# Five schedule changes in a routed-expert transformer kernel, with the row statistics of attention's output made on ScalarE

## The chip, the cores and the metric

The kernel runs on one core of one Trainium2 chip. The metric is the time of one execution on the device in microseconds, as the median of several runs. The engines are TensorE (PE in the profile, its weight loads PEld), VectorE (DVE), ScalarE (ACT), GpSimd (POOL) and SyncE (SP), which issues most transfers.

## What is computed

`x` has 16 batches of 512 tokens of 128 values (8192 tokens). The block is a macaron: a feed-forward layer with routed experts, attention, and the same feed-forward layer again.

```python
def _layernorm(x, axis=-1, eps=1e-05):
    m = jnp.mean(x, axis=axis, keepdims=True)
    v = jnp.var(x, axis=axis, keepdims=True)
    return (x - m) / jnp.sqrt(v + eps)
...
x = x + 0.5 * ffn(_layernorm(x))      # 8 experts, top 2 of them, and a shared expert
x = x + attn(_layernorm(x))           # 16 heads of 8, relative positions, softmax over 512 keys, Wo and bo
x = x + 0.5 * ffn(_layernorm(x))
```

The feed-forward layer normalizes its input a second time (with `ln_gamma` and `ln_beta`), computes 8 router logits, picks the two largest, and adds the two gated expert outputs to the shared expert's output.

## The kernel before

The residual stream `XR` (called `residual` in the profile) stays in SBUF for the whole program: 64 groups of 128 tokens, `JT` = 4 groups in a batch. All engines run programs of their own and meet at semaphores only. There are four parts after one another, each a block that all engines enter and leave together.

1. `route` (f1): first layer's routing and experts. GpSimd scatters rows to DRAM, sorted by expert, and the experts' results back to token order, in indirect transfers of 128 rows. The change does not touch it.
2. `combine`: per batch, VectorE adds the two gated expert results to `XR` (L1083, eight scalar_tensor_tensor), makes statistics (L1090, L1094) and later transposes a V tile (L1098); GpSimd makes the reciprocal roots (L1065 to L1070); ScalarE normalizes (L1116) and empties Q, K and V (L1125).
3. `attention`: 1024 score tiles (`n`), 64 for each batch (`NQ`), taken in pairs `U`. One tile is 8 queries times 16 heads on 128 partitions by 512 keys. For each pair, GpSimd expands the queries into masked weights (L1431, L1433; `NS` = 4 pairs of buffers, so it waits for the scores of four pairs back), TensorE makes the scores (L1495, L1507), VectorE the negative maxima (L1843), ScalarE the exponentials with row sums (L1958), VectorE transposes the pair before (L1640), and TensorE multiplies by the values in four pieces for every 16 tiles (L1472). TensorE issues the key products of tile n+2 before the last products of tile n, so it needs the expansion of a pair one pair early.
   Between the tiles, work on the batch that is finished is put in at fixed tiles: each engine's loop asks `due(n, AT_X)`, which names the batch, if any, whose step X falls on tile n. The steps are: project through Wo on TensorE and copy (AT_O 28), add to `XR` on GpSimd (AT_ADD 38), statistics and aggregation on VectorE (AT_STATS 38, AT_AGGR 40), `root` on GpSimd (AT_ROOT 50: variance, mean, power, shift), normalize and copy rows on ScalarE (48 to 52), transpose back on TensorE (AT_TURN 54), logits (58), and for each pair of batches the top-2 choice, the ranks, the places and 16 scatters (AT_SEND 96, one in every 2 tiles). GpSimd also adds the bias `bo` to a batch's `XR` (L1441), at tile 32 of the next batch.
   After the last tile the same block runs the second layer's experts: 71 tiles of 256 rows. Per tile TensorE transposes (L1546), makes gate and up (L1561 to L1563) and down (L1574), ScalarE the Silu (L1941, L1942) and copies of weights (L1933), VectorE casts, products and the copy of the result (L1800 to L1819), and GpSimd scatters each result in two indirect transfers (L1407). The last batch's projection, statistics (VectorE, after tile 4), normalization and routing are put between the first of these tiles, and its 16 scatters (L1400) stand in GpSimd's queue between result 9 and result 10.
4. `finish`: for each batch, two loads of expert results, GpSimd multiplies one by its gate (L2061) and adds it (L2063), VectorE adds the other (L2071); ScalarE normalizes (L2098), TensorE transposes (L2116) and makes the shared expert (L2121, L2122, L2127), ScalarE empties the transpose (L2106) and takes Silu (L2108), VectorE multiplies (L2076) and adds (L2081), SyncE stores (L2053). `psgate` and `psup` have one buffer each, and SyncE issues the loads of batch s+1 behind the store of batch s-2.

## Time and profile before

| what | value |
|---|---|
| median of 3 runs | 2342.0 us (2339.04 to 2348.95) |
| the profiled execution | 2354.61 us |
| its span | 2352.8 us |
| mean granted TensorE clock | 0.954 |

The span runs from the first to the last instruction that the profile shows; the execution's own time is 1.8 us more. The profile's busy shares are averages over parts with different limits, so the parts have to be read one by one: `combine` from 525 to 605 us, attention's tiles from 619 to 1899, the second experts from 1905 to 2258, `finish` from 2261 to the end. An instruction's reported time overlaps with that of its neighbour by about 0.1 us, so lengths of sequences are taken from start to start.

### The profile page before, as it was taken

The page shows a single profiled execution, that of the slowest core. Times are in us where ns is not written, and L with a number is a line of the kernel's source. Part 1 is how long each engine was busy: PE and PEld are TensorE (multiplying, and loading weights), DVE is VectorE, ACT ScalarE, POOL GpSimd, SP SyncE. Part 2 cuts the span into 40 slices and gives each one's busy share as a digit, 9 for nine tenths or more (in the row PEclk, how much of TensorE's full clock was granted, in tenths as well). Part 3 has the DMA queues.
Part 4 walks back from the last instruction along what each step waited for, and adds up shares of the span by engine and source line. Part 5 has one row for each costly group of instructions (what it writes and reads, how often), then busy time and mean ns, then how long its engine had stood idle before and what let it go on. Part 6 is the DMA issues. An engine that isn't in the chain of part 4 may idle for free. (4 is left out here: it accounts for less than half of the span.)

```text
span 2352.8 us, 64120 instructions
## 1 busy us (share of the span) xinstructions
PE 2075.8 (88%) x22864; PEld 1247.6 (53%) x22865; DVE 1833.1 (78%) x3826; ACT 1358.2 (58%) x3317; POOL 1345.5 (57%) x1961
## 2 busy tenths in 40 slices
PE   7555989977899999999999999999999987598966
PEld 4345988873344444444444444444444467588844
DVE  6553656658699999999999999999999965365544
ACT  4333444438666676666666666666676654254444
POOL 3665444443355558667676586585675743544444
PEclk8777999989999999999999999999999998699989
DMA  5223342227510112021111101120110041122134
GB/s 157 71 68 91 94 143 61 63 75 241 153 34 2 33 33 46 7 40 45 23 25 39 33 20 33 34 51 2 41 44 29 30 147 45 61 75 61 53 90 142
DMA packets 161413, 149.01 MB, mean 63 GB/s; under 512 B 51602, under 2 KB 135698, under 8 KB 160594
## 3 DMA queue, kind: packets, MB, share of 16 engines
q1 hardware_dynamic: 141984, 109.36, 17.9%
q0 software_dynamic: 17280, 35.56, 4.5%
q8 instruction: 163, 2.67, 0.5%
q14 instruction: 112, 0.92, 0.1%
q10 hardware_dynamic: 1874, 0.51, 0.1%
HBM read 86.76 MB, written 62.55 MB: 63 GB/s over the span
## 5 line engine op out<-in xcount | busy, mean ns | idle before, releaser
L1507 PE MATMUL ps_scores<-c_relw,arena_stats 64*64 64x512 f32 x4096 | 959.2, 599 | 0.0
L1958 ACT ACTIVATE arena_probs<-ps_scores,neg_max 128x512 f32<-128x512 f32 x1024 | 697.8, 684 | 407.4 <-DVE neg_max L1843 399.9
L1843 DVE TENSOR_REDUCE neg_max<-ps_scores 128x1 f32<-128x512 f32 x1024 | 654.2, 665 | 40.0 <-PE ps_scores L1507 36.1
L1495 PE MATMUL ps_scores<-arena_rows,arena_stats 64*64 64x512 f32 x2048 | 485.0, 599 | 17.2 <-POOL arena_stats L1433 11.7
L1495 PE MATMUL ps_scores<-c_batch,arena_stats 64*64 64x512 f32 x2048 | 476.7, 598 | 5.6 <-POOL arena_stats L1433 2.6
L1507 PEld LDWEIGHTS ps_scores<-c_relw,arena_stats 64*64 64x64 f32 x4096 | 276.4, 132 | 249.0 <-issue 189.2
L1640 DVE STREAM_TRANSPOSE arena_weights<-arena_probs 128x1024 f32<-128x1024 f32 x256 | 313.9, 1226 | 1.7 <-ACT arena_probs L1958 1.7
L1640 DVE STREAM_TRANSPOSE arena_results<-arena_probs 128x1024 f32<-128x1024 f32 x256 | 314.0, 1227 | 0.0
L1431 POOL TENSOR_TENSOR arena_stats<-c_batch,c_mask 128x128 f32<-128x128 f32 x256 | 122.0, 477 | 232.5 <-PE ps_scores L1507 232.2
L1407 POOL DMA_INDIRECT expert_out<-arena_results,f2x_to x142 | 141.3, 995 | 145.0 <-issue 142.6
L1431 POOL TENSOR_TENSOR arena_stats<-arena_rows,c_mask 128x128 f32<-128x128 f32 x256 | 123.5, 482 | 167.4 <-PE ps_scores L1507 164.4
L1958 ACT ACTIVATION_READ_ACCUMULATOR arena_probs<-ps_scores,neg_max 128x1 f32 x1024 | 199.9, 195 | 0.0
L1495 PEld LDWEIGHTS ps_scores<-arena_rows,arena_stats 64*64 64x64 f32 x2048 | 131.2, 132 | 125.0 <-issue 86.4
L1495 PEld LDWEIGHTS ps_scores<-c_batch,arena_stats 64*64 64x64 f32 x2048 | 136.6, 132 | 108.8 <-issue 88.9
L1365 POOL TENSOR_TENSOR row_recip<-row_sum,minus_one 128x16 f32<-128x16 f32 x64 | 186.6, 2915 | 8.3 <-ACT arena_probs L1958 8.3
L386 POOL DMA_INDIRECT dispatched<-f1d_n,f1d_idx x128 | 126.1, 985 | 93.7 <-DVE f1d_idx L534 57.0
L392 POOL DMA_INDIRECT expert_out<-f1d_n,f1x_to x94 | 92.6, 986 | 101.6 <-issue 101.6
L1574 PE MATMUL ps_values<-c_batch,arena_results 128*128 x852 | 113.3, 284 | 34.9 <-DVE arena_results L1811 32.4
L958 PE MATMUL f1d_bank<-f_Wd,f1d_act 128*128 x852 | 111.7, 282 | 29.3 <-DVE f1d_n L642 18.0
L1817 DVE TENSOR_TENSOR arena_results<-ps_scores,arena_results 128x512 f32<-128x512 f32 x71 | 48.9, 689 | 111.3 <-ACT arena_results L1941 98.9
L650 DVE TENSOR_TENSOR f1d_act<-f1d_bank,f1d_act 128x512 f32<-128x512 f32 x71 | 48.7, 686 | 111.1 <-ACT f1d_act L834 104.0
L1561 PE MATMUL ps_scores<-f2x_Xh,f2x_Th 128*128 128x256 f32 x426 | 128.2, 301 | 7.9 <-issue 7.1
(321 smaller groups left out, 4372.1 us busy)
## 6 DMA issues: line engine op xcount, KB each, us to landing
qkv_record<-f1c_rec SPq DMA_DIRECT2D x16, 768.0 KB, 3.9
c_batch<-dispatched SPq DMA_DIRECT2D x71, 129.0 KB
arena_rows<-dispatched SPq DMA_DIRECT2D x71, 129.0 KB
c_Os<-expert_out SPq DMA_DIRECT2D x32, 256.0 KB, 3.7
c_batch<-qkv_record SPq DMA_DIRECT2D x32, 256.0 KB
arena_rows<-qkv_record SPq DMA_DIRECT2D x32, 256.0 KB
f1c_Y<-expert_out SPq DMA_DIRECT2D x16, 256.0 KB, 4.3
f2c_Y<-expert_out SPq DMA_DIRECT2D x16, 256.0 KB, 3.4
```

What stands on the lines that cost most here:

```text
L386: pool.indirect_dma_start(xd, bass.IndirectOffsetOnAxis(idx[:, k, t:t + 1], 0), n0[k][s % NR][:, j, :], None).then_inc(s_sc[s % 4], 16)
L958: m = nc.tensor.matmul(xY[:, g, :], xh[q][:, k, g * P:(g + 1) * P], w, start=k == 0 and g == 0, stop=k == FC - 1 and g == NS - 1, skip_gro ...
L1365: tt(rr[:, G % 2, :], rs[:, G % 2, :], minus[:], ALU.pow).then_inc(s_rr, 1)
L1407: pool.indirect_dma_start(yd, bass.IndirectOffsetOnAxis(to[y][:, g:g + 1], 0), Ys[y][:, g, :], None).then_inc(s_st[q], 16)
L1431: tt(SK[u % NS], qk, mk, ALU.mult).then_inc(s_ex, 1)
L1495: m = nc.tensor.matmul(out, SK[n // 2 % NS][p, h, :, :].rearrange("p h a -> p (h a)"), KT[q][p, h, :], start=True, stop=False)
L1507: m = nc.tensor.matmul(out, SR[n // 2 % NS][p, h, :, :].rearrange("p h a -> p (h a)"), R[p, w0:w0 + L], start=False, stop=True)
L1561: nc.tensor.matmul(dst, wh, Xh[q][:], start=True, stop=False)
L1574: m = nc.tensor.matmul(xY[:, g, :], xh[q][:, k, g * P:(g + 1) * P], w, start=k == 0 and g == 0, stop=k == FC - 1 and g == NG2 - 1, skip_gr ...
L1640: nc.vector.transpose(PT[G % 2][:, :, 2 * pair:2 * pair + 2, :, :].rearrange("p r i h a -> p r (i h a)"), Pr[U % NPAIR].rearrange("p i (r ...
L1843: reduce_max(nmx[U % NPAIR][:, n % 2:n % 2 + 1], psS[U % NPAIR][n % 2][:], AX, negate=True).then_inc(s_mx, 1)
L1958: nc.scalar.activation(Pr[s][:, n % 2, :], psS[s][n % 2][:], ACT.Exp, bias=nmx[s][:, n % 2:n % 2 + 1], accum_out=rs[:, G % 2, tt:tt + 1]). ...
```

## The change

1. GpSimd adds the output bias in `combine`, behind each batch's normalization, in place of tile 32 in attention.
2. The projection and the transposition back are split: one of the four 128-token products behind each of four tiles, in place of four behind one.
3. The 16 scatters of a pair of batches are 4 tiles apart in place of 2 (but for batches 12 and 13).
4. In the second experts, result n from 10 on is scattered only when TensorE has finished the gate and up products of tile n+12, the distance shrinking by one for every 6 results, down to n+2.
5. In `finish`, gate and up have two PSUM buffers each, and ScalarE takes the Silu of a batch one step later.
6. The statistics of attention's output: ScalarE sums each of the four groups (a Copy with accumulated output, tiles 37, 39, 41, 43), GpSimd makes the negative mean (tile 46), ScalarE squares the differences with accumulation (tiles 45 to 51), and GpSimd makes the root (tile 54). The steps behind move by 3 to 6 tiles. For the last batch all eight ScalarE instructions stand behind expert tile 4.

```diff
-AT_O, AT_ADD, AT_STATS, AT_AGGR, AT_ROOT, AT_ROWS, AT_COPY = 28, 38, 38, 40, 50, 48, 52
-AT_TURN, AT_LOGITS, AT_TOP, AT_EXP, AT_PICK, AT_RANK, AT_PLACE, AT_SEND = 54, 58, 62, 63, 64, 82, 86, 96
+AT_O, AT_ADD, AT_SUM, AT_MEAN, AT_SQUARE, AT_ROOT, AT_ROWS, AT_COPY = 30, 38, 37, 46, 45, 54, 53, 57
+AT_TURN, AT_LOGITS, AT_TOP, AT_EXP, AT_PICK, AT_RANK, AT_PLACE, AT_SEND = 60, 63, 66, 67, 68, 86, 90, 96
...
+                if s.on(-2, NB):
+                    wait(pool, (s_C, JT * s.n(-1)))
+                    x = XR[:, bass.ds(JT * s.n(-2), JT), :]
+                    nc.gpsimd.tensor_tensor(x, x, K["bob"][:].unsqueeze(1).broadcast_to([P, JT, D]), ALU.add).then_inc(s_bo, 1)
+            run_steps(pool, 0, NB + 2, 4, NB, emit)
...
+            def mean(b):
+                wait(pool, (s_bn, JT * (b + 1)), (s_nr, JT * b))
+                ts(nm[:], total[:], -1.0 / D, 0.0, ALU.mult, ALU.add).then_inc(s_ln, 1)
+
             def root(b):
-                ch = Chain(pool, s_ln, KLN * b)
+                ch = Chain(pool, s_ln, KLN * b + 1)
                 wait(pool, (s_ag, JT * (b + 1)))
-                ch(ts(ve[:], mv[:, tokens(b), 1], 1.0 + LN_EPS, LN_EPS * LN_EPS, ALU.mult, ALU.add))
-                ch(ts(nm[:], mv[:, tokens(b), 0], -1.0, 0.0, ALU.mult, ALU.add))
-                ch.hold(1)
+                ch(ts(ve[:], squares[:], (1.0 + LN_EPS) / D, LN_EPS * LN_EPS, ALU.mult, ALU.add))
+                ch.hold()
...
             def result(n):
                 q, y = n % 4, n % YR
+                if n >= HELD:
+                    pool.wait_ge(x_gu, min(ET, n + 3 + max(0, 10 - (n - HELD) // 6)))
...
                 for x in range(TOPK * JP):
-                    if pair_due(n, AT_SEND + 2 * x) is not None:
-                        send(pair_due(n, AT_SEND + 2 * x), x)
+                    for apart in (2, 4):
+                        p = pair_due(n, AT_SEND + apart * x)
+                        if p is not None and apart == (2 if p == EARLY_B // 2 - 1 else 4):
+                            send(p, x)
...
-                if due(n, AT_O) is not None:
-                    project(due(n, AT_O), range(JT), side)
-                if due(n, AT_TURN) is not None:
-                    turn(due(n, AT_TURN), range(JT), side)
+                for j in range(JT):
+                    at, part = AT_O + j - JT + 1, side[:, j * P:(j + 1) * P]
+                    if due(n, at) is not None:
+                        project(due(n, at), j, part)
+                    at = AT_TURN + j - JT + 1
+                    if due(n, at) is not None:
+                        turn(due(n, at), j, part)
...
-                if due(2 * U, AT_STATS) is not None:
-                    stats(due(2 * U, AT_STATS))
-                if due(2 * U, AT_AGGR) is not None:
-                    aggr(due(2 * U, AT_AGGR))
...
+            def summed(b, j):
+                wait(act, (s_xo, b + 1), (s_ln, KLN * b), (s_ag, JT * b), (s_bn, JT * b + j))
+                nc.scalar.activation(unused[:], XR[:, JT * b + j, :], ACT.Copy, accum_out=total[:, j:j + 1]).then_inc(s_bn, 1)
+
+            def squared(b, j):
+                wait(act, (s_ln, KLN * b + 1), (s_ag, JT * b + j))
+                nc.scalar.activation(unused[:], XR[:, JT * b + j, :], ACT.Square, bias=nm[:, j:j + 1],
+                                     accum_out=squares[:, j:j + 1]).then_inc(s_ag, 1)
...
                 for j in range(JT):
+                    if due(n, AT_SUM + 2 * j) is not None:
+                        summed(due(n, AT_SUM + 2 * j), j)
+                    if due(n, AT_SQUARE + 2 * j) is not None:
+                        squared(due(n, AT_SQUARE + 2 * j), j)
...
-            for s in range(NB):
+            for s in range(NB + 1):
                 if s + 1 < NB:
                     normalize(s + 1)
...
+                if s >= 1:
+                    b = s - 1
+                    wait(act, (s_gu, b + 1), (s_h, b - 1))
+                    nc.scalar.activation(sg[b % 2][:], psG[b % 2][:], ACT.Silu).then_inc(s_sg, 1)
...
-                    wait(pe, (s_nT, b + 1), (s_sg, b), (s_h, b))
+                    wait(pe, (s_nT, b + 1), (s_sg, b - 1), (s_h, b - 1))
```

## Rows read from the trace of the kernel before

**Rows 1.** The page's totals: busy us, share of the span, number of instructions.

```profile
PE 2075.8 (88%) x22864; PEld 1247.6 (53%) x22865; DVE 1833.1 (78%) x3826; ACT 1358.2 (58%) x3317; POOL 1345.5 (57%) x1961
```

**Rows 2.** Windows: us; busy us of PE, PEld, DVE, ACT, POOL; clock; DMA; GB/s.

```profile
525.00:605.00 80.00, 59.09 (x185) 27.17 (x183) 62.70 (x266) 60.42 (x124) 27.98 (x64) 0.96 0.84 252
614.00:1899.00 1285.00, 1255.63 (x17123) 548.56 (x17123) 1242.81 (x1831) 864.14 (x2347) 849.82 (x1423) 1.00 0.15 32
1905.00:2258.00 353.00, 287.14 (x2309) 277.34 (x2301) 191.09 (x556) 160.46 (x304) 161.02 (x165) 0.92 0.23 71
2261.00:2352.80 91.80, 61.99 (x256) 36.59 (x256) 41.99 (x96) 46.15 (x97) 36.95 (x32) 0.91 0.48 136
```

**Rows 3.** DVE timeline in attention: start us, us, instruction, count, idle before.

```profile
1699.48 1.24 DVE L1843 TENSOR_REDUCE neg_max<-ps_scores 128x1 f32<-128x512 f32 x2
...
1707.47 1.24 DVE L1843 TENSOR_REDUCE neg_max<-ps_scores 128x1 f32<-128x512 f32 x2
...
1709.80 1.24 DVE L1843 TENSOR_REDUCE neg_max<-ps_scores 128x1 f32<-128x512 f32 x2
```

**Rows 4.** DVE's waits from 693 to 1886 us: us, times, longest.

```profile
DVE neg_max L1843 <- PE ps_scores L1507: 30.7, 44, 1.0
```

**Rows 5.** ACT timeline, the same pair as the second of rows 3.

```profile
1709.40 0.20 ACT L1958 ACTIVATION_READ_ACCUMULATOR arena_probs<-ps_scores,neg_max 128x1 f32 x1
```

**Rows 6.** Groups by line, 693 to 1886 us: busy us, mean ns.

```profile
L1901 ACT ACTIVATE c_Os<-residual,c_shift,c_rs 128x128 f32<-128x128 f32 x40 | 19.6, 490 | 0.0
...
L1441 POOL TENSOR_TENSOR residual<-residual,c_bob 128x512 f32<-128x512 f32 x15 | 19.1, 1271 | 0.0
```

**Rows 7.** Timeline, POOL, PEld and DVE, around tile 50 of batch 15.

```profile
1871.20 1.04 POOL L1387 TENSOR_TENSOR c_rs<-f_ve,minus_half 128x4 f32<-128x4 f32 x1
...
1872.33 0.20 POOL L1389 TENSOR_TENSOR c_shift<-f_nm,c_rs 128x4 f32<-128x4 f32 x1
...
1873.78 0.49 POOL L1431 TENSOR_TENSOR arena_stats<-arena_rows,c_mask 128x128 f32<-128x128 f32 x1
...
1874.70 0.13 PEld L1495 LDWEIGHTS ps_scores<-arena_rows,arena_stats 64*64 64x64 f32 x1 [1.05 <-POOL arena_stats L1433]
...
1875.89 1.51 DVE L1843 TENSOR_REDUCE neg_max<-ps_scores 128x1 f32<-128x512 f32 x2 [0.78 <-PE ps_scores L1507]
```

**Rows 8.** Timeline, POOL and ACT, in the second experts.

```profile
2010.95 0.96 POOL L1407 DMA_INDIRECT expert_out<-arena_results,f2x_to  x1 [0.30 <-issue]
...
2027.61 0.96 POOL L1407 DMA_INDIRECT expert_out<-arena_results,f2x_to  x1 [0.30 <-issue]
...
2032.69 0.60 ACT L1941 ACTIVATE arena_results<-ps_scores 128x512 f32<-128x512 f32 x1 [18.41 <-remote]
```

**Rows 9.** The end of the second experts: ACT's last Silu, POOL's last scatter.

```profile
2250.17 0.60 ACT L1941 ACTIVATE arena_results<-ps_scores 128x512 f32<-128x512 f32 x1 [4.10 <-PE ps_scores L1563]
...
2256.72 0.96 POOL L1407 DMA_INDIRECT expert_out<-arena_results,f2x_to  x1 [0.31 <-issue]
```

**Rows 10.** DVE timeline in `combine`.

```profile
565.98 0.71 DVE L1098 STREAM_TRANSPOSE f1c_rec<-f1c_Vf 128x512 f32<-128x512 f32 x1 [1.49 <-ACT f1c_Vf L1125]
...
575.80 0.71 DVE L1098 STREAM_TRANSPOSE f1c_rec<-f1c_Vf 128x512 f32<-128x512 f32 x1 [1.48 <-ACT f1c_Vf L1125]
```

**Rows 11.** One line's instructions, L2071: count, ns min/median/max, first and last start.

```profile
L2071 DVE SCALAR_TENSOR_TENSOR residual<-c_Os,f_gate,residual x32: 339/346/1419, 2265.3 to 2333.8; 128x128 f32<-128x128 f32 x32
```

**Rows 12.** Timeline of `finish`, DVE and POOL.

```profile
2300.70 0.69 DVE L2081 SCALAR_TENSOR_TENSOR residual<-f2c_psY,residual 128x512 f32<-128x512 f32 x1 [0.89 <-PE f2c_psY L2127]
...
2305.56 0.69 DVE L2081 SCALAR_TENSOR_TENSOR residual<-f2c_psY,residual 128x512 f32<-128x512 f32 x1 [0.25 <-PE f2c_psY L2127]
...
2306.10 1.04 POOL L2061 TENSOR_TENSOR c_Os<-c_Os,f_gate 128x512 f32<-128x512 f32 x1 [1.96 <-ACT f2c_xn L2098]
...
2308.51 1.14 DVE L2071 SCALAR_TENSOR_TENSOR residual<-c_Os,f_gate,residual 128x128 f32<-128x128 f32 x4 [1.66 <-POOL residual L2063]
```

**Rows 13.** ACT's table loads in the second experts, by form.

```profile
L1941 ACT ACT_TABLE_LOAD x2 | 2.6, 1283 | 0.0
```

97 lines of the change are left out of this document (44 added, 53 removed).

## The prediction

> **What bounds the kernel now.** I read the page's totals first: TensorE looks busiest at 88%, VectorE has 78% [rows 1]. These are averages over unlike parts, so the windows come next: one for each part that the change touches [rows 2]. In attention's tiles (1285 us, more than half of everything) VectorE is busy 1242.8 us and TensorE 1255.6; TensorE's busy time is modelled for pipelined instructions, so this view alone doesn't decide. The VectorE timeline does. A pair of tiles whose neighbours hold nothing else takes 2.33 us from start to start (1707.47 to 1709.80), with no idle time [rows 3]. 512 pairs make 1193 us of the 1285, and VectorE waits for scores only 30.7 us in 1193 us [rows 4]. So in attention every microsecond on VectorE counts, and so does each idle one; ScalarE (864) and GpSimd (850) have room on average [rows 2], but both are links in the loop. In the second experts and in `finish` nobody is saturated, so timelines are read there for what comes late.
>
> **The change part by part.**
>
> *Statistics off VectorE.* Three pairs that hold one batch's statistics and aggregation take 7.99 us (1699.48 to 1707.47) where three bare pairs would take 3 x 2.33 = 6.99 [rows 3]: 1.0 us. It is saved for 15 batches in the tile loop: -15.0 us.
>
> *Statistics on ScalarE.* The trace has no sum or square of 128x128 with accumulation. Nearest: ScalarE's 128x128 with bias and scale, 490 ns [rows 6], and the accumulator's read, 200 ns behind an exponential [rows 5]. With 0.1 us of overlap that is 0.58 us. Below it cannot fall under the 0.49; above I take two such instructions' worth, 1.2. I take 0.58. In a pair that starts at R, ScalarE's last read starts at R+1.93 (1709.40 against 1707.47) and ends at R+2.13; the new instruction runs from about R+2.04 to R+2.62. The next pair's first exponential can't start before its own maximum, about R+3.0 (R+2.33+0.68), so in eight pairs of each batch the work fits with 0.4 us left. ScalarE's time costs nothing by itself.
>
> *Two new waits on GpSimd.* This is what I weigh most. GpSimd expands up to four pairs ahead, so it reaches tile 46 early and stands there until ScalarE's fourth sum, behind tile 43's exponential. Queued behind it are the expansion of tiles 48 and 49 and whatever scatter is due; TensorE waits for that expansion before the last products of tile 46, and VectorE waits for TensorE. Prices: from an expansion's start to TensorE's restart 0.92 us (1873.78 to 1874.70), from there to VectorE's maximum 1.19 (to 1875.89) [rows 7]. The mean: ScalarE ready at R+2.62, 0.09 for the semaphore (as between the end of the power, 1872.24, and the shift, 1872.33), one small operation like the shift 0.20 [rows 7], then 0.92 and 1.19: VectorE can go at R+5.02, where R is the start of pair 42. It wants to at R+4.66, two pairs on. Idle 0.36. The root, behind the square at tile 51: R+2.71, variance 0.20+0.09, power and shift 1.13+0.20 [rows 7], then 0.92 and 1.19: R+6.44 against R+4.66. Idle 1.78. Together 2.14 us per batch, x15 = +32.1 us. In the kernel before, `root` at tile 50 waited for VectorE's aggregation at tile 40, which was long done, so it cost GpSimd time but no such wait. VectorE can't make up idle time, as it is the bound. Bounds: half of that (+16) if TensorE has more in hand than these rows show, and a fifth more (+37).
>
> *Scatters every 4 tiles, products split, bias moved.* These act on the 30.7 us of idle time [rows 4]. Waits such as the 0.78 us at 1875.89 [rows 7] fall in the batches that scatter in every pair: GpSimd needs 0.92 for an expansion and some 1.28 for a scatter, 2.20 of a pair's 2.33, and has a power for each 16 tiles on top [rows 7, 8]. With half the scatters it has room. The other waits sit where TensorE puts four products behind one tile. Taking the bias from tile 32 frees 1.27 us of GpSimd per batch [rows 6], which had no one waiting. I take 28 of the 30.7 away and leave 3 for TensorE's values, turns and logits: -27.7. Bounds 0 and -30.7.
>
> Attention: -15.0 + 32.1 - 27.7 = -10.6 us.
>
> *Bias in `combine`.* The 1.27 us addition [rows 6] follows the shift in GpSimd's order, while VectorE is in its eight additions. VectorE's cycle takes 9.82 us for two batches, with one wait of 1.49 [rows 10]. In `finish` a VectorE operation of the same kind, 0.346 us, took up to 1.419 while GpSimd ran a 128x512 addition [rows 11]: 1.07 us of holding. So each addition may hold VectorE by 1.1 to 1.2; one in two falls into the wait of 1.49, the other moves the cycle. 7 cycles x 1.15 = +8 us; bounds 0 (no overlap) and +16. The Trainium skill ("GPSIMD Engine Reference", Specifications) says that GpSimd's SBUF interfaces are shared with VectorE, with contention where VectorE's instruction has two SBUF inputs; by that rule the 8 us stand, and without any contention the sum would be 8 us lower. The trace agrees with its 1.419 us [rows 11].
>
> *Results held back.* GpSimd issues indirect transfers without a pause: the last batches' 16 scatters of rows up to 2010.95, where the first of fourteen results follows, the last at 2027.61; (2027.61 - 2010.95) / 13 is 1.28 us for each [rows 8], so the burst began near 1990.5. In this stretch the other engines stand nearly still: a Silu at 2032.69 follows 18.41 us of idle time, 4 us after the last issue ends. Whatever TensorE lacks there, it comes back when the issues end. With results 10 to 16 held until later tiles, the burst is 16 long, and 14 x 1.27 = 17.7 us go. Bounds 0 (the stall stays) and -17.7.
> Against it stand two costs. The last batch's eight statistics now stand in ScalarE's queue behind tile 4: 8 x 0.5 us and the mean between, 4.3 us, in place of 1.2 us on VectorE; TensorE waits for ScalarE's next copy: +3. And at the end, results 67 and 68 wait for the last gate and up (about 2250.1, when the last Silu starts), so eight scatters of 1.27 follow it, to 2260.4, where now the last one ends at 2257.7 [rows 9]: +2.8. Second experts: -17.7 + 3 + 2.8 = -11.9 us.
>
> *Two PSUM buffers in `finish`.* A batch takes 4.86 us now (2300.70 to 2305.56), a chain of normalization, transposition, gate and up and Silu, one after another. With two buffers it opens, and what is late next is the load: from VectorE's final addition at 2300.70 over store, load issue and landing to the multiplication at 2306.10, and to VectorE's gated addition at 2308.51 and 1.07 more: 8.88 us for two batches, 4.44 each [rows 12]. TensorE's own work is about 3.6 (61.99 us busy for 16 batches [rows 2], less what ran at the low clock). So 15 x 0.42 = 6.3, and some 2 at the start, where the first Silu no longer holds back a normalization: -8.3. Bounds -3 (some loads land later) and -19 (3.6 each).
>
> **Sum.** -10.6 + 8 - 11.9 - 8.3 = -22.8 us. Made against the profiled execution (span 2352.8 and 1.8 around it, 2354.6) it gives 2331.8; that execution lies 12.6 above the median, and the same difference from the median gives 2319.2.
>
> **The rivals.**
> - *The burst isn't what holds TensorE.* Then the stall stays for its own reasons (the code of tiles 16 to 24, say) and 17.7 come back: 2337. For it: the long idle of ScalarE begins only at 2014.3 (2032.69 - 18.41), some 24 us into the burst. Against: the end of the stall fits the end of the burst.
> - *`finish` runs at TensorE's pace and the bias is free*: 2319 - 10.7 - 8 = 2300. For it: the loads might land sooner than the 4 to 5 us that lie between addition and multiplication [rows 12]; against: SyncE still issues them behind the store.
> - *The old idle times stay* (TensorE's pieces cost as before wherever they are put) and the new waits add: +27.7, 2347.
> - *Slower: ScalarE's new instruction is longer than the gap.* The gap is 0.58 + 0.4. Each 0.1 us of length puts off both new waits of a batch by 0.1 (15 x 0.2 = 3 us), and above 0.98 also moves 8 pairs (15 x 0.8 = 12 us). The break-even of the whole change is near 1.06 us (14 from longer waits, 10 from the pairs); at 1.2 it gives 2319 + 18.6 + 26.4 = 2364. For it: no row times it. Against: both parts of it have rows [rows 5, 6].
> - *Square needs a table of its own.* Then each of the 60 squares between exponentials brings two loads of 1283 ns [rows 13]: +154 us, 2473. The Trainium skill ("ScalarE: Activation LUTs", Table sets: the hidden batching unit) says that functions come in named sets and that relu, copy, identity and abs are in every one; Square is not in that list. No run here shows a Square. I think it as cheap a function as those.
>
> **How the numbers follow.** Chances: forecast 0.57, the burst 0.15, the faster one 0.12, idle times stay 0.06, long instruction 0.07, table 0.03. The likeliest gives 2319, its own range is 2305 to 2330. The range for 8 in 10 takes in the faster rival and the burst rival, 2298 to 2342. Within 0.5% (what a measurement of this kernel can tell from no change) means 2330.3 to 2353.7. Faster: 0.57 + 0.12 + 0.03 of the burst rival's = 0.72. Same: 0.12 of it and 0.05 of the staying idle times = 0.17. Slower: 0.07 + 0.03 + 0.01 = 0.11.
>
> **What would show it.** In attention: no statistics on VectorE; GpSimd idle before the mean and before the variance, with ScalarE as releaser; VectorE idle about 0.3 and 1.7 us twice per batch, before tiles 46 and 54, and hardly elsewhere; ScalarE's square with its read 0.58 us; no table load between tiles. In `combine`: the two-batch cycle near 11 us. In the second experts: one burst of 16 issues, a stall of about 18 us less. In `finish`: 4.4 us per batch, with GpSimd's multiplication waiting for loads. The prediction falls if the two new waits cost 3.7 us per batch in place of 2.1, which alone eats the gain (15 x 1.6 = 24), or if the stall stays.

## The result and the profile after

| | before | after |
|---|---|---|
| median of 10 runs each | 2347.6 us (2337.3 to 2362.5) | 2380.8 us (2362.9 to 2393.8) |
| ratio after / before | | 1.0136, 95% interval 1.0099 to 1.0174 |
| profiled execution, its span | 2354.6, 2352.8 us | 2375.8, 2374.0 us |

The change made the kernel 33 us slower, where 23 us faster was forecast.

The page's totals of the changed kernel answer to [rows 1]. VectorE has 128 instructions less, ScalarE 256 more (64 sums, 64 squares, and their reads).

```profile
PE 2099.5 (88%) x22864; PEld 1245.5 (52%) x22865; DVE 1852.7 (78%) x3698; ACT 1410.9 (59%) x3573; POOL 1338.8 (56%) x1961
```

The windows of the four parts, with the columns and cuts of [rows 2]:

```profile
513.30:600.30 87.00, 62.45 (x186) 27.98 (x184) 74.69 (x267) 60.15 (x125) 49.11 (x80) 0.93 0.78 233
609.50:1954.00 1344.50, 1283.90 (x17123) 545.05 (x17123) 1243.26 (x1710) 909.79 (x2586) 825.39 (x1407) 0.99 0.14 31
1959.60:2283.40 323.80, 282.42 (x2299) 276.54 (x2299) 195.08 (x548) 163.75 (x319) 155.33 (x163) 0.95 0.25 78
2286.40:2374.00 87.60, 60.02 (x256) 38.57 (x256) 44.95 (x96) 46.58 (x97) 37.12 (x32) 0.83 0.51 144
```

The second row says most: attention's window is 59.5 us longer, and VectorE is busy as long as before (1243.3 against 1242.8) though it has lost 121 instructions there. A busy time can hold waiting: a pair of maxima that had to wait for scores shows 1.51 us below, a bare one 1.24 [rows 3].

Lengths between fixed points serve better than windows from here on: `combine` from the first to the last bn_stats, attention's tiles from VectorE's first to its last maximum, second experts from the first to the last Silu of a tile, `finish` from the first to the last final addition. In us, from one profiled execution each:

| kernel | combine | attention's tiles | second experts | finish |
|---|---|---|---|---|
| before | 73.0 | 1278.3 | 340.2 | 73.0 |
| changed | 80.0 | 1337.5 | 311.0 | 70.5 |
| `stats_dve` | 79.1 | 1300.7 | 309.6 | 73.4 |
| `send_later` | 79.5 | 1323.3 | 309.7 | 70.9 |
| `unsplit` | 78.8 | 1324.6 | 311.0 | 70.4 |
| `dense` | 80.0 | 1295.6 | 311.8 | 72.2 |
| `three_back` | 73.1 | 1348.8 | 342.7 | 70.2 |
| `stats_only` | 73.1 | 1359.4 | 342.1 | 70.3 |
| `best_act` | 73.3 | 1260.2 | 312.0 | 71.5 |
| `best_dve` | 73.0 | 1267.1 | 309.2 | 72.4 |
| `moved_only` | 72.9 | 1315.8 | 344.1 | 70.2 |
| `before_send4` | 72.9 | 1262.7 | 343.9 | 70.2 |
| `before_split` | 73.0 | 1295.0 | 341.5 | 70.2 |
| `best_bias40` | 73.1 | 1259.6 | 313.7 | 71.3 |

The two parts ahead of `combine`, which no kernel here touches, differ between executions: 205 to 226 us to the first Silu, 263 to 301 from there to the last. In the profile after they are 12.7 us shorter together (498.0 against 510.7) than in the one before, which is why the spans differ by 21 and the medians by 33. The four columns repeat far better: the same code gives 72.9 to 73.3 in `combine`, and an even batch whose tiles are as before takes 78.1 us in before and in `before_send4`. One thing does not repeat. In several kernels where GpSimd waits for the places (below), single odd batches come out some 1.6 us longer than their neighbours with the same work: one of six in the changed kernel (87.7 against 86.0) and in `dense`, two in `stats_dve`, four in `unsplit`. Differences of a few us between such kernels are read with that in mind.

### The profile page after: what moved, and what is told of

Same layout as the page of the kernel before. It is cut to its first block, busy times and chain, and to the rows that moved or that the text cites. A ratio compares the mean times of both kernels' runs of the same rounds, so it can differ in the third digit from the quotient of the medians.

```text
span 2374.0 us, 64582 instructions
## 1 busy us (share of the span) xinstructions
PE 2099.5 (88%) x22864; PEld 1245.5 (52%) x22865; DVE 1852.7 (78%) x3698; ACT 1410.9 (59%) x3573; POOL 1338.8 (56%) x1961
## 3 DMA queue, kind: packets, MB, share of 16 engines
q8 instruction: 163, 2.67, 0.5%
## 4 chain that ended last, share of the span: by engine, by line
PE 38%; DVE 13%; issue 12%; POOL 6%; ACT 3%; another core or an unknown queue 0%; DVEq 0%; DMA 0%; ACTq 0%; POOLq 0%; SPq 0%
PE ps_scores L1507 12%; PE ps_scores L1519 10%; DVE neg_max L1846 7%; PE ps_values L1484 5%; DVE arena_weights L1653 3%; PE ps_values L1582 3%; ACT arena_probs L1963 2%; PE ps_scores L1569 1%; PE ps_scores L1571 1%; PE ps_scores L1570 1%; POOL dispatched L1408 1%; DVE arena_results L1653 1%; POOL arena_stats L1445 1%; POOL arena_stats L1447 1%; PE ps_side L1526 1%
## 5 line engine op out<-in xcount | busy, mean ns | idle before, releaser
L1519 PE MATMUL ps_scores<-c_relw,arena_stats 64*64 64x512 f32 x4096 | 972.2, 602 | 0.0
L1846 DVE TENSOR_REDUCE neg_max<-ps_scores 128x1 f32<-128x512 f32 x1024 | 664.5, 670 | 101.1 <-PE ps_scores L1519 87.6
L1507 PE MATMUL ps_scores<-arena_rows,arena_stats 64*64 64x512 f32 x2048 | 494.9, 604 | 35.9 <-POOL arena_stats L1447 34.5
L1507 PE MATMUL ps_scores<-c_batch,arena_stats 64*64 64x512 f32 x2048 | 481.7, 600 | 19.6 <-POOL arena_stats L1447 17.5
L1519 PEld LDWEIGHTS ps_scores<-c_relw,arena_stats 64*64 64x64 f32 x4096 | 268.0, 133 | 248.7 <-issue 189.5
L1417 POOL DMA_INDIRECT expert_out<-arena_results,f2x_to x142 | 138.1, 973 | 118.1 <-issue 41.9
L945 PE MATMUL f1d_bank<-f1x_Xh,f1x_Th 128*128 128x256 f32 x426 | 127.5, 299 | 0.5 <-DVE f1x_Xl L631 0.5
L1570 PE MATMUL ps_scores<-f2x_Xl,f2x_Th 128*128 128x256 f32 x426 | 123.0, 289 | 1.5 <-issue 1.5
```

Source lines behind the costliest of these rows:

```text
L945: nc.tensor.matmul(dst, wh, Xh[q][:], start=True, stop=False)
L1417: pool.indirect_dma_start(yd, bass.IndirectOffsetOnAxis(to[y][:, g:g + 1], 0), Ys[y][:, g, :], None).then_inc(s_st[q], 16)
L1507: m = nc.tensor.matmul(out, SK[n // 2 % NS][p, h, :, :].rearrange("p h a -> p (h a)"), KT[q][p, h, :], start=True, stop=False)
L1519: m = nc.tensor.matmul(out, SR[n // 2 % NS][p, h, :, :].rearrange("p h a -> p (h a)"), R[p, w0:w0 + L], start=False, stop=True)
L1570: nc.tensor.matmul(dst, wh, Xl[q][:], start=False, stop=False)
L1846: reduce_max(nmx[U % NPAIR][:, n % 2:n % 2 + 1], psS[U % NPAIR][n % 2][:], AX, negate=True).then_inc(s_mx, 1)
```

## Where attention's time went

In attention one start of VectorE's maxima to the next is one pair of tiles; bare it is 2.32 us. The table has the means over batches 2 to 13, for the tiles where most of the differences lie (a pair is named by its first tile; "whole" is the sum over all 32 pairs of a batch, those not shown included).

```
batch tile  before changed stats_dve send_later unsplit dense best_act best_dve moved_only
even   0     2.32   3.27    3.25      3.27       3.27    3.27   3.26     3.24     3.11
even  28     3.20   3.53    3.53      3.52       2.32    3.53   2.32     2.32     2.32
even  30     2.58   3.17    3.16      3.17       3.46    3.16   3.46     3.46     3.46
even  38     3.07   2.32    3.07      2.32       2.32    2.32   2.32     3.07     3.07
even  52     2.32   3.82    2.32      3.82       3.82    2.32   2.32     2.32     2.32
even  58     3.34   2.96    2.32      2.96       2.32    2.93   2.32     2.32     2.32
even  60     2.32   2.87    2.67      2.87       2.74    2.87   2.70     2.32     2.32
odd    0     2.46   3.11    3.11      3.11       3.11    3.11   3.11     3.11     3.11
odd   26     2.54   2.66    2.66      2.66       2.66    2.66   3.55     3.54     3.45
odd   30     2.32   4.28    4.45      2.84       4.42    4.31   2.40     2.40     4.71
odd   32     2.32   3.31    3.42      2.32       3.98    3.28   2.32     2.32     4.40
odd   48     3.18   2.65    2.32      2.65       2.66    2.32   2.32     2.32     2.60
odd   52     2.38   3.85    2.32      3.85       3.86    2.32   2.32     2.32     2.33
odd   54     3.33   2.58    2.33      2.58       2.59    2.32   2.32     2.32     2.49
odd   58     3.43   3.01    2.32      3.01       2.58    2.93   2.32     2.32     2.49
odd   60     2.32   2.86    2.67      2.86       2.77    2.87   2.33     2.32     4.58
whole even  78.1   81.7    79.6      81.7       80.0    79.4   77.7     77.9     77.9
whole odd   82.5   86.3    83.6      84.0       86.4    83.2   79.4     80.3     88.4
```

**The root's wait, as forecast.** GpSimd's timeline in the changed kernel, around the root of one batch:

```profile
1499.53 0.43 POOL L1447 TENSOR_TENSOR arena_stats<-c_batch,c_mask 128x128 f32<-128x128 f32 x1
1505.85 0.19 POOL L1393 TENSOR_SCALAR f_ve<-f_squares 128x4 f32<-128x4 f32 x1 [5.89 <-ACT f_unused L1900]
1506.12 1.01 POOL L1395 TENSOR_TENSOR c_rs<-f_ve,minus_half 128x4 f32<-128x4 f32 x1
1507.21 0.20 POOL L1397 TENSOR_TENSOR c_shift<-f_nm,c_rs 128x4 f32<-128x4 f32 x1
1507.36 0.48 POOL L1445 TENSOR_TENSOR arena_stats<-c_batch,c_mask 128x128 f32<-128x128 f32 x1
```

TensorE's weight loads and VectorE behind it:

```profile
1508.27 0.13 PEld L1507 LDWEIGHTS ps_scores<-c_batch,arena_stats 64*64 64x64 f32 x1 [1.99 <-POOL arena_stats L1447]
```

```profile
1503.14 1.43 DVE L1846 TENSOR_REDUCE neg_max<-ps_scores 128x1 f32<-128x512 f32 x2
...
1509.46 1.51 DVE L1846 TENSOR_REDUCE neg_max<-ps_scores 128x1 f32<-128x512 f32 x2 [1.42 <-PE ps_scores L1519]
```

From the expansion (1507.36) to TensorE 0.91 us, from there to VectorE 1.19: the links of [rows 7]. VectorE goes on at R+6.32 (R = 1503.14) where R+6.44 was worked out. ScalarE's square behind the exponential is short, too:

```profile
1505.28 0.39 ACT L1900 ACTIVATE f_unused<-residual,f_nm 128x128 f32<-128x128 f32 x1
1505.57 0.19 ACT L1900 ACTIVATION_READ_ACCUMULATOR f_unused<-residual,f_nm 128x1 f32 x1
```

The read ends at R+2.62, the time that the prediction gave it. No table load stands between tiles.

**A third wait, not forecast.** GpSimd's timeline in an odd batch: the first scatter of the pair waits for the places.

```profile
1389.05 0.20 POOL L1401 TENSOR_TENSOR f_pdiff<-f_v 128x8 f32<-128x8 f32 x1
1395.10 1.06 POOL L1408 DMA_INDIRECT dispatched<-c_Os,f_idx  x1 [5.85 <-DVE f_idx L1706]
```

VectorE in the same stretch:

```profile
1394.66 0.15 DVE L1706 CAST f_idx<-f_v 128x16 uint32<-128x16 f32 x1
1395.40 0.69 DVE L1846 TENSOR_REDUCE neg_max<-ps_scores 128x1 f32<-128x512 f32 x1 [0.58 <-PE ps_scores L1519]
...
1398.30 1.51 DVE L1846 TENSOR_REDUCE neg_max<-ps_scores 128x1 f32<-128x512 f32 x2 [1.06 <-PE ps_scores L1519]
1401.40 1.51 DVE L1846 TENSOR_REDUCE neg_max<-ps_scores 128x1 f32<-128x512 f32 x2 [0.45 <-PE ps_scores L1519]
```

AT_PLACE went from 86 to 90 and its last step from tile 90 to 94, but AT_SEND stayed at 96. GpSimd, up to four pairs ahead, reaches the scatter long before VectorE has made `f_idx`, and the expansions queue behind it. It is the mechanism that I had worked out for mean and root, at a wait that I did not look for, since the scatter's own tile does not move.

## The experiments

Each ratio is against the kernel before, measured again beside the run: its median was 2349.0 us for experiments 1 to 4, 2350.2 for 5 to 8, and 2367.5 for 9 to 12. So times of different groups are not compared, only ratios and lengths of parts.

**1. The five changes, at the new tile numbers (`stats_dve`).** bn_stats and bn_aggr back on VectorE; every other step stays where the change put it.

```diff
+                if due(2 * U, AT_STATS) is not None:      # AT_STATS, AT_AGGR = 38, 40
+                    stats(due(2 * U, AT_STATS))
+                if due(2 * U, AT_AGGR) is not None:
+                    aggr(due(2 * U, AT_AGGR))
...
-                if due(n, AT_MEAN) is not None:
-                    mean(due(n, AT_MEAN))
```

> The changed kernel with the statistics back on VectorE (bn_stats behind tile 38, bn_aggr behind tile 40), every other step where the change put it: the five changes alone. Theory 1, GpSimd stands in order behind the mean and the root: the waits before tiles 46 and 54 go (VectorE's pairs 46 to 54 of the changed kernel are 2.2 us per batch above bare ones), 15 x 2.2 = -33 us, and VectorE's statistics come back, +15, and 3 us of the last batch go: 21 us faster than the changed kernel, 1.005 of the kernel before. Rival, ScalarE's new instructions slow the exponentials over a whole stretch: then the pairs from 37 to 52 shrink one by one, and the sum is larger than 21. Whatever is left above the kernel before (about 12 us) belongs to the five changes, which I forecast at 13 to 36 us faster.

Measured: ratio 0.9972 (0.9946 to 0.9999); attention's tiles 36.8 us below the changed kernel, not 18. The pairs 44 to 54 became bare, as forecast. But pair 58 did too (2.96 to 2.32), and 60 nearly: here VectorE's statistics (pair 38, 3.07) let TensorE get ahead, and TensorE's later pieces cost less. The rival falls: the pairs 38 to 42, beside ScalarE's sums, are bare in the changed kernel. The five changes and the renumbering leave attention's tiles at 1300.7, 22.4 above the kernel before.

**2. The first scatter 4 tiles later (`send_later`).**

```diff
+                    for at, apart in ((96, 2), (100, 4)):      # 96 for batches 12 and 13
+                        p = pair_due(n, at + apart * x)
```

> The changed kernel with the scatters of a pair of batches (but for batches 12 and 13) beginning at step 100 in place of 96. In the changed kernel the places end at step 94, two tiles ahead of the first scatter, where the kernel before had six tiles between; GpSimd, which runs ahead by up to 8 tiles, waits 5.85 us for them in the profile, and VectorE's pairs 30 and 32 of every second batch take 4.28 and 3.31 us. Theory, a third wait in GpSimd's order that my prediction had missed: these two pairs fall to about what the even batches show (3.5 and 3.2 less what is bare), 1 to 2.5 us for each pair of batches, x6 = 6 to 15 us faster than the changed kernel. Rival, the idle time there is TensorE's split projection at tiles 27 to 30: nothing changes.

Measured: ratio 1.0081 (1.0041 to 1.0120); attention's tiles -14.2. The odd pairs 30 and 32 fall from 4.28 and 3.31 to 2.84 and 2.32. The third wait is shown.

**3. The products together again (`unsplit`).**

```diff
-                    at, part = AT_O + j - JT + 1, side[:, j * P:(j + 1) * P]
-                    if due(n, at) is not None:
-                        project(due(n, at), j, part)
-                    at = AT_TURN + j - JT + 1
-                    if due(n, at) is not None:
-                        turn(due(n, at), j, part)
+                    part = side[:, j * P:(j + 1) * P]
+                    if due(n, AT_O) is not None:
+                        project(due(n, AT_O), j, part)
+                    if due(n, AT_TURN) is not None:
+                        turn(due(n, AT_TURN), j, part)
```

> The changed kernel with the four products of the projection behind tile 30 and the four of the transposition back behind tile 60, in place of one behind each of four tiles. Theory, the split costs: the pairs 58 to 64 of the changed kernel are 2.5 us per batch above bare ones where the kernel before had 1.3, and pairs 28 and 30 2.06 where it had 1.12; with the products together it should come back to that, 15 x 2.1 = 31 us faster than the changed kernel, about 1.000 of the kernel before. Rival, TensorE's work costs the same however it is cut, and what is more in the changed kernel comes from what stands beside it (steps moved by 3 to 6 tiles onto TensorE's products by the values at 57 and 61): within 5 us of the changed kernel.

Measured: ratio 1.0096 (1.0075 to 1.0117); attention's tiles -12.9, less than half of the theory's 31. Even batches gain 1.7 us (28 and 30: 0.9, 58 to 60: 0.8), but odd ones nothing: their pairs 58 and 60 gain 0.5, and 30 and 32, at the wait for the places, lose 0.8. TensorE's rows show the price of the split. In the changed kernel, one piece behind each tile, 1.43 to 1.44 us from piece to piece:

```profile
968.29 0.49 PE L1526 MATMUL ps_side<-c_wo,attn_out 128*128 128x128 f32 x2
968.71 0.64 PE L1507 MATMUL ps_scores<-c_batch,arena_stats 64*64 64x512 f32 x1
...
969.73 0.49 PE L1526 MATMUL ps_side<-c_wo,attn_out 128*128 128x128 f32 x2
```

In `unsplit`, a bare tile (969.22 to 970.08, 0.86 us), the products by the values, and the four pieces together:

```profile
969.22 0.59 PE L1519 MATMUL ps_scores<-c_relw,arena_stats 64*64 64x512 f32 x1
...
970.08 0.59 PE L1519 MATMUL ps_scores<-c_relw,arena_stats 64*64 64x512 f32 x1
...
970.95 0.59 PE L1507 MATMUL ps_scores<-c_batch,arena_stats 64*64 64x512 f32 x1
971.47 1.08 PE L1484 MATMUL ps_values<-arena_weights 128*32 128x128 f32 x32
972.48 0.64 PE L1507 MATMUL ps_scores<-c_batch,arena_stats 64*64 64x512 f32 x1
972.96 0.59 PE L1507 MATMUL ps_scores<-c_batch,arena_stats 64*64 64x512 f32 x1
...
973.50 1.16 PE L1526 MATMUL ps_side<-c_wo,attn_out 128*128 128x128 f32 x8
974.59 0.64 PE L1519 MATMUL ps_scores<-c_relw,arena_stats 64*64 64x512 f32 x1
```

A tile has two groups of score products, so one group takes 0.43 us to the next. One piece adds 1.43 - 0.86 = 0.57, four pieces together 974.59 - 972.96 - 0.43 = 1.20: apart they cost TensorE 2.3 us. And the values add 972.48 - 970.95 - 0.43 = 1.10 for every two pairs, so a pair costs TensorE 2 x 0.86 + 0.55 = 2.27 us where VectorE takes 2.32. That is the number that the prediction lacked: TensorE can make up 0.05 us in a pair, so a piece that is put anywhere comes out as VectorE's idle time soon after, less what little TensorE is ahead. The table agrees: with the projection's four products behind tile 28 (before), pairs 28 and 30 of an even batch are 1.14 us above bare ones, and behind tile 30 (`unsplit`) they are 1.14 again, with all of it at 30.

**4. Sums and squares in successive tiles (`dense`).**

```diff
-                    if due(n, AT_SUM + 2 * j) is not None:         # 37, 39, 41, 43
+                    if due(n, AT_SUM + j) is not None:             # 37, 38, 39, 40
...
-                    if due(n, AT_SQUARE + 2 * j) is not None:      # 45, 47, 49, 51
+                    if due(n, AT_SQUARE + j) is not None:          # 43, 44, 45, 46
```

> The changed kernel with ScalarE's sums behind tiles 37, 38, 39, 40 (in place of every second tile, 37 to 43) and its squares behind tiles 43, 44, 45, 46 (in place of 45 to 51); mean and root stand at 46 and 54 as before. Theory 1, the cost is the distance between ScalarE's last statistic and GpSimd's step that waits for it: at 6 and 8 tiles the wait for the root goes, 15 x 1.8 = 27 us, and most of the mean's, 15 x 0.3: about 30 us faster than the changed kernel, near 1.001 of the kernel before. Rival, ScalarE has no room for two of these in a pair (0.40 + 0.49 us beside two exponentials): pairs 38 to 46 grow by 0.1 to 0.4 us each, and half or more of the gain is gone.

Measured: ratio 0.9981 (0.9960 to 1.0002); attention's tiles -41.9. Pairs 44 to 54 are bare but for 0.1 at 50, so ScalarE has room for two in a pair, and the cost of both waits lies in the distance. It was 41.9 / 15 = 2.8 us per batch; 2.14 was forecast. GpSimd's root in `dense` hardly waits:

```profile
1400.27 0.19 POOL L1388 TENSOR_SCALAR f_nm<-f_total 128x4 f32<-128x4 f32 x1
...
1406.71 0.19 POOL L1393 TENSOR_SCALAR f_ve<-f_squares 128x4 f32<-128x4 f32 x1 [0.43 <-ACT f_unused L1900]
```

Against `stats_dve`, moving the statistics off VectorE is worth 5.1 us once the waits are gone, not 15. Some 1.6 of the 5.1 is the one more long odd batch of `stats_dve`.

**5. Three edits undone, each in its own part (`three_back`).** Bias in attention, no held results, the old `finish`.

```diff
+                    if t == NQ // 2:
+                        x = XR[:, tokens(b), :]
+                        tt(x, x, bob[:].unsqueeze(1).broadcast_to([P, JT, D]), ALU.add).then_inc(s_bob, 1)
...
-                if n >= HELD:
-                    pool.wait_ge(x_gu, min(ET, n + 3 + max(0, 10 - (n - HELD) // 6)))
...
-        psG, psU = ([ps(c, f"{tag}_ps{x}{q}", [P, L]) for q in range(2)] for x in ("gate", "up"))
+        psG, psU = (ps(c, f"{tag}_ps{x}", [P, L]) for x in ("gate", "up"))
```

> The changed kernel with three of its edits undone, each in a stage of its own, so the profile tells them apart: the bias is added in attention behind tile 32 again, the results of the second experts are not held back, and finish has one PSUM buffer for gate and up with Silu in its old place. By stage of the profile, against the changed kernel. combine 80.0 us to 73 (the added GpSimd addition holds VectorE). Attention's tiles 1337.5, within 3 (GpSimd has 1.3 us to spare at tile 32). Second experts 311.0: theory, the 16 results of the burst are what holds TensorE, so the stall in front of tile 18 goes from 13 back to 32 us and the later tiles from 3.9 back to 4.3 us each, +29; rival, only the burst matters and the later pace is the steps' own, +18; rival, the burst isn't the cause, 0. finish 70.5 to 73. Sum about 22 us slower than the changed kernel.

Measured: ratio 1.0336 (1.0300 to 1.0371). `combine` 73.1, as expected. Second experts +31.7, the theory's larger figure: the stall in front of tile 18 is 32.4 us again, and the later pace 4.25 us a tile in place of 3.94. `finish` 70.2, as short as with two buffers. Attention's tiles +11.3, which I had expected within 3: the bias at tile 32 costs the odd batches 1.9 us each (88.2 against 86.3), the even ones nothing.

**6. The sixth change without the five (`stats_only`).** `three_back` with the products together and the scatters 2 apart.

```diff
-                    for apart in (2, 4):
+                    for apart in (2,):
```

> The sixth change alone: the statistics on ScalarE with the mean at tile 46, the root at 54 and all later steps at the changed kernel's tiles, but the bias in attention, the products of the projection and the transposition together behind one tile, the scatters 2 tiles apart, no held results and the old finish. Theory: the waits in GpSimd's order cost here what they cost in the changed kernel (it stood 37 us above the kernel with the statistics on VectorE in attention's tiles), and the moved places and logits another 20: attention's tiles 1278 + 37 + 20 = 1335, 1.024 of the kernel before. Rival, the waits cost that much only together with the five changes (the split products use up what TensorE is ahead): 1300, 1.01.

Measured: ratio 1.0315 (1.0273 to 1.0358); attention's tiles 1359.4, above the theory's 1335 and far from the rival's 1300. Its odd batches take 92.1 us: with a scatter in every pair GpSimd has no room to catch up after a wait. So the sixth change does not owe its cost to the five; the 4 tiles between scatters soften it. But this run has the renumbering in it, too. `moved_only` (experiment 9) has the same tile numbers and differs from it only in the statistics: 1315.8. Of the 81 us above the kernel before, 37.5 are the renumbering and 43.6 the statistics on ScalarE with their waits.

**7 and 8. What the first four point to (`best_act`, `best_dve`).** Products together, scatters from 100, bias at tile 32; statistics on ScalarE as in `dense`, or on VectorE as in `stats_dve`.

> What the first four runs point to, with the statistics on ScalarE: the changed kernel with the sums at tiles 37 to 40 and the squares at 43 to 46 (attention's tiles -42 us against the changed kernel), the products of projection and transposition together (-13), the scatters from step 100 on (-14), and the bias in attention (combine -7). Added up: attention's tiles 1269, the whole 2305 us, 0.982 of the kernel before. Rival: the three edits in attention fill the same idle time, and the gains don't add: 1285, 0.989.

> The same with the statistics on VectorE as in the kernel before (tiles 38 and 40). Theory, VectorE bounds attention as my prediction had it: its 1.0 us per batch comes on top, 15 us slower than the version with the statistics on ScalarE. Rival, TensorE is as close a bound (1.73 us for a pair's scores and 0.55 for its share of the products by the values, 2.28 of VectorE's 2.33): then what VectorE is spared, TensorE takes back, and the two versions are within 5 us.

Measured: 0.9791 (0.9748 to 0.9833) and 0.9816 (0.9788 to 0.9845) of the kernel before, medians 2299.2 and 2303.2. The gains add up: attention's tiles 1260.2 where 1269 was expected. By the whole time the two cannot be told apart, as their intervals overlap. In attention's tiles they are 6.9 us apart, 0.46 per batch of the 1.03 that VectorE is spared: between theory (15) and rival (within 5). The table shows the mechanism: `best_act` gains 1.03 at pairs 38 and 40, and in even batches pays 0.81 of it back at 60 (2.70 against 2.32) and 62 (2.87 against 2.44), where TensorE's transposition and logits stand; in odd batches it keeps nearly all. One wait for the places is left in both: batches 12 and 13 still start their scatters at step 96, and the last batch's pairs 30 and 32 take 4.22 and 4.73 us in `best_act`; that batch takes 89.0 us where the kernel before has 84.4. No run moved that step.

**9. The tile numbers alone (`moved_only`).** The kernel before, with these numbers (AT_SUM, AT_MEAN and AT_SQUARE are not used in it):

```diff
-AT_O, AT_ADD, AT_STATS, AT_AGGR, AT_ROOT, AT_ROWS, AT_COPY = 28, 38, 38, 40, 50, 48, 52
-AT_TURN, AT_LOGITS, AT_TOP, AT_EXP, AT_PICK, AT_RANK, AT_PLACE, AT_SEND = 54, 58, 62, 63, 64, 82, 86, 96
+AT_O, AT_ADD, AT_SUM, AT_MEAN, AT_SQUARE, AT_ROOT, AT_ROWS, AT_COPY = 30, 38, 37, 46, 45, 54, 53, 57
+AT_STATS, AT_AGGR = 38, 40
+AT_TURN, AT_LOGITS, AT_TOP, AT_EXP, AT_PICK, AT_RANK, AT_PLACE, AT_SEND = 60, 63, 66, 67, 68, 86, 90, 96
```

> The kernel before with the changed kernel's tile numbers and nothing else: projection at 30, root 54, rows 53 to 56, transposition back 60, logits 63, choice and places 4 later, the first scatter still at 96; statistics on VectorE at 38 and 40, products together, scatters 2 apart, bias at tile 32, nothing held, old finish. I had costed this move at nothing. Theory: it costs the wait of the first scatter for the places (two tiles behind the last of them in place of six), about 3 to 4 us per pair of batches, the bias held against the places at 26 (+0.8), and the transposition and logits in tiles 60 to 65 (+0.6 per batch): attention's tiles 1278 + 40 = 1318, 1.017 of the kernel before. Rival: these tiles only move the same idle time, 1283.

Measured: ratio 1.0156 (1.0127 to 1.0184); attention's tiles 1315.8, +37.5 against the kernel before. The renumbering alone makes the kernel as much slower as the whole change (1.0136). All of it is in odd batches (88.4 us against 82.5): 4.5 at the wait for the places (30, 32), 0.9 at 26, where GpSimd's bias addition falls beside the places (experiment 12), and 2.3 at pair 60, against 1.7 less elsewhere. The wait at pair 60 is a further one. GpSimd, with a scatter in every pair, has nothing in hand when its reciprocal of 2.94 us comes, and the next batch's first expansion, which TensorE needs before the last products of tile 62, starts late; TensorE and VectorE follow at the distances of [rows 7], 0.94 and 1.20 us:

```profile
1265.32 2.94 POOL L1366 TENSOR_TENSOR row_recip<-row_sum,minus_one 128x16 f32<-128x16 f32 x1
...
1269.99 0.48 POOL L1438 TENSOR_TENSOR arena_stats<-c_batch,c_mask 128x128 f32<-128x128 f32 x1
...
1270.93 0.13 PEld L1502 LDWEIGHTS ps_scores<-c_batch,arena_stats 64*64 64x64 f32 x1 [2.01 <-issue]
...
1272.13 1.51 DVE L1850 TENSOR_REDUCE neg_max<-ps_scores 128x1 f32<-128x512 f32 x2 [2.04 <-PE ps_scores L1514]
```

With the scatters 4 tiles apart it is gone: pair 60 of the odd batches takes 2.67 us in `stats_dve` and 2.32 in `best_dve`.

**10. Scatters 4 apart alone (`before_send4`).**

> The kernel before with the scatters of a pair of batches 4 tiles apart (batches 12 and 13 stay at 2). Theory, the part of my prediction on them holds by itself: in odd batches the pairs at 48, 50 and 54 lose their excess of 0.86, 0.26 and 1.01 us, 7 x 2.1 = 15 us off attention's tiles (1263), 0.994 of the kernel before. Rival: TensorE is that close behind (2.28 of 2.33 us in a pair) that it takes the idle time at its own next step: 1275.

Measured: ratio 0.9940 (0.9919 to 0.9961); attention's tiles -15.6. Pairs 48, 50 and 54 of odd batches are bare. This part of the prediction holds: the excess there was GpSimd's, not TensorE's.

**11. The products apart alone (`before_split`).** The diff of the change, with the projection behind tiles 27 to 30 and the transposition behind 53 to 56.

> The kernel before with the projection's four products behind tiles 27 to 30 and the four of the transposition back behind tiles 53 to 56, one each. Theory: each switch between the score products' 64x64 shape and a full one costs TensorE time (a tile with one such product takes 1.43 us from start to start where a bare one takes 0.87, and all four together add 1.2 us), 4 x 0.57 - 1.2 = 1.1 us per step, of which 0.9 showed on VectorE: 15 x 2 x 0.9 = 27 us, attention's tiles 1305, 1.011 of the kernel before. Rival: in this kernel TensorE is ahead enough at these tiles, 0 to 10 us.

Measured: ratio 1.0085 (1.0058 to 1.0112); attention's tiles +16.7. Slower, as by the theory, but 0.56 us per step and not 0.9. Presumably TensorE is further ahead at these tiles in the kernel before; no run shows it.

**12. The bias at tile 40 (`best_bias40`).** Against `best_act`:

```diff
-                    if t == NQ // 2:
+                    if t == 40:
```

> The fastest version so far (statistics on ScalarE, sums and squares in successive tiles, products together, scatters from step 100, bias in attention) with the bias at tile 40 in place of 32. In that version the pair at tile 26 of every second batch takes 3.55 us with no idle time, since GpSimd, up to 8 tiles ahead, makes the bias while VectorE makes the places; at 40 VectorE has only maxima and transpositions beside it. Theory, contention of GpSimd's addition with VectorE's small operations: 7 x 0.9 = 6 us off attention's tiles (1254), 0.9975 of the version before it. Rival: the maxima and transpositions are held as much: 0.

Measured: attention's tiles 1259.6, 0.6 us less where the theory had 6; ratio 0.9807 (0.9785 to 0.9830), not to be told from `best_act`. The stretching is as the theory says, the gain is not. In `best_act` GpSimd adds the bias while VectorE makes the places, and a VectorE instruction beside it takes 1.00 us:

```profile
1348.25 1.27 POOL L1450 TENSOR_TENSOR residual<-residual,c_bob 128x512 f32<-128x512 f32 x1
```

```profile
1348.02 0.64 DVE L1843 TENSOR_REDUCE neg_max<-ps_scores 128x1 f32<-128x512 f32 x1
1348.60 1.00 DVE L1694 TENSOR_TENSOR f_po<-f_rk,f_fill 128x64 f32<-128x64 f32 x1
```

and in `best_bias40`, with nothing beside it, 0.20:

```profile
1362.79 0.20 DVE L1694 TENSOR_TENSOR f_po<-f_rk,f_fill 128x64 f32<-128x64 f32 x1
```

The odd pair 26 falls from 3.55 to 2.66. But odd pairs 60 and 62 rise from 2.33 and 2.52 to 2.70 and 2.87; TensorE no longer gets ahead while VectorE is held at 26, which fits 2.27 against 2.32. VectorE is spared 0.9 us and keeps 0.2.

## Why the prediction was wrong

The sum of the parts, in us against the kernel before:

| step | forecast | measured | from |
|---|---|---|---|
| scatters, split, bias (and the tile numbers) in attention | -27.7 | +22.4 | `stats_dve` |
| new waits on GpSimd | +32.1 | +41.9 | changed less `dense` |
| statistics off VectorE | -15.0 | -5.1 | `dense` less `stats_dve` |
| bias in `combine` | +8 | +7.0 | stage lengths |
| second experts | -11.9 | -29.2 | stage lengths |
| `finish`, with its start | -8.3 | -4.2 | stage lengths |
| sum | -22.8 | +32.8 | |

That the sum comes within 0.4 us of the medians' 33.2 is partly luck: each length is from one execution, and the parts ahead of `combine`, which take 485 to 523 us in the fourteen kernels with the same code, are not in it.

**The step that failed** is "Scatters every 4 tiles, products split, bias moved": "I take 28 of the 30.7 away". It is 50 of the 56 us between forecast and result. One by one its edits measured -15.6 for the scatters (`before_send4`), +16.7 for the split (`before_split`) and -11.3 for the bias (`three_back`, so with the new tile numbers; at the old ones no run shows it), and +37.5 for the renumbering (`moved_only`), which the prediction had costed at nothing without saying so. They add to +27.3 where all of them together gave +22.4. Two readings were wrong:
- The idle time of [rows 4] that the scatters do not cause was put down to where four products stand behind one tile, as if it could be smoothed away. But it is TensorE's shortage: 2.27 us for a pair against 2.32, and four pieces apart cost it more (2.3 us) than together (1.2). The rows to see it were at hand: TensorE busy 1255.6 of 1285 [rows 2]; I set it aside as modelled and let VectorE's timeline decide alone.
- The renumbering changes distances. The prediction checked the distances of the two steps that had a new producer and not those of the others. Places to first scatter shrank from 6 tiles to 2, which costs 14.2 us in the changed kernel (`send_later`).

**New waits: mechanism right, measured 30% above the forecast.** Against `dense`, the pairs 44 to 48 before the mean are 0.4 us longer in even and 0.7 in odd batches in place of 0.36, those at the root (50 to 54) 1.9 and 2.0 in place of 1.78, and in odd batches another 0.45 stands behind it.

**Statistics off VectorE: -15.0 was mis-sized.** The instructions cost 1.03 us per batch, as forecast, but in a loop with two engines that near to each other the other one takes back over a half (`best_act`) to two thirds (`dense`).

**ScalarE's instruction, table, bias in `combine`: right.** Square 0.394 and read 0.192 us; a two-batch cycle of `combine` is 10.95 us (551.42 to 562.37) where 11 was forecast against [rows 10]:

```profile
551.42 0.71 DVE L1103 STREAM_TRANSPOSE f1c_rec<-f1c_Vf 128x512 f32<-128x512 f32 x1 [0.47 <-ACT f1c_Vf L1130]
...
562.37 0.68 DVE L1103 STREAM_TRANSPOSE f1c_rec<-f1c_Vf 128x512 f32<-128x512 f32 x1
```

**Second experts: the burst was the cause, with a larger gain.** The stall in front of tile 18 went from 32.3 to 13.1 us, 19.2 where 17.7 was worked out. It now lies in one burst of 16 issues, GpSimd and ScalarE (answering to [rows 8]):

```profile
2048.98 1.16 POOL L1408 DMA_INDIRECT dispatched<-f_n,f_idx  x1 [14.74 <-DVE f_idx L1706]
...
2068.33 0.96 POOL L1408 DMA_INDIRECT dispatched<-c_Os,f_idx  x1 [0.30 <-issue]
```

```profile
2059.05 0.60 ACT L1946 ACTIVATE arena_results<-ps_scores 128x512 f32<-128x512 f32 x1 [5.27 <-remote]
2071.72 0.56 ACT L1933 ACTIVATE arena_rows<-ps_side,beta_col,gamma_col 128x256 f32<-128x256 f32 x1 [11.02 <-remote]
```

The last batch's statistics on ScalarE cost 2.7 us at tile 4 (6.4 in place of 3.7; +3 forecast). Not forecast: the later tiles run at 3.94 us each in place of 4.25, some 13 us over 41 tiles. The eight scatters at the end came: the last starts 9.1 us behind the last Silu in place of 6.5 [rows 9], +2.5 where 2.8 was forecast. But the first final addition comes 24.5 us behind that Silu in place of 26.2, so they did not lengthen the way to `finish`.

How the burst holds the other engines, the prediction left open, and no run settles it. In the kernel before, TensorE's products late in the burst have 2.4 us of idle time between them, with no releaser that the profile shows:

```profile
2017.92 0.37 PE L1561 MATMUL ps_scores<-f2x_Xh,f2x_Th 128*128 128x256 f32 x1 [2.44 <-issue]
2020.70 0.37 PE L1562 MATMUL ps_scores<-f2x_Xl,f2x_Th 128*128 128x256 f32 x1 [2.41 <-issue]
```

**`finish`: no gain.** An undisturbed two-batch cycle is as worked out, 8.91 us (2309.77 to 2318.68) for 8.88, with the load as the last to come:

```profile
2309.77 0.68 DVE L2095 SCALAR_TENSOR_TENSOR residual<-f2c_psY,residual 128x512 f32<-128x512 f32 x1
...
2318.68 0.68 DVE L2095 SCALAR_TENSOR_TENSOR residual<-f2c_psY,residual 128x512 f32<-128x512 f32 x1
```

```profile
2315.21 1.04 POOL L2075 TENSOR_TENSOR c_Os<-c_Os,f_gate 128x512 f32<-128x512 f32 x1 [4.17 <-DMA c_Os<-expert_out]
```

But the old `finish` takes 70.2 to 70.3 us in five other kernels, the new one 70.4 to 73.4 in eight. Two things were missed. The new one does not keep its cycle: of the seven in the profile after, one takes 12.2 us, one 9.9 and one 9.6, and the mean is 4.70 us per batch, not 4.44. And the old one takes 4.87 only up to the last two intervals, which are 4.32 and 2.54, so the gain of 0.42 did not hold for all 15. The 73.0 of the profile before was a long one, with intervals of 6.60 and 6.00 near its end. What makes single cycles long was not looked into.

**What stays open**: why the later expert tiles run faster with held results was not tested apart from the burst (`three_back` shows that both go with the holding), and the difference of the two parts ahead of `combine` between executions was not looked into.

## What to carry to other kernels

Where one engine's instructions are put between another's work at fixed steps and a third runs ahead of both, list every producer and consumer after a renumbering and compare each distance with how far the consumer runs ahead, also for steps whose own number stays. Before calling one engine the bound, work out the pace of the next one from its own start-to-start times; with 2.27 against 2.32 us, the other takes back half or more of what one is spared, and only edits that shorten both, or remove a wait that stops both, move the time by their full worth.
